# Products that nobody reads in the first sixteen shared-expert steps of a two-layer decoder

**Profiler page.** One profiled execution on the slowest core, in us unless ns is written; L12 is line 12 of the kernel. 1 busy time (PEld: TensorE's weight loads), 2 busy tenths in 40 slices (PEclk: granted clock), 3 DMA queues, 4 the chain that ended last, 5 costly groups with the idle time before them and its releaser, 6 DMA issues.

```text
span 1275.5 us, 24752 instructions
## 1 busy us (share of the span) xinstructions
PE 1130.9 (89%) x8485; PEld 940.2 (74%) x8485; DVE 866.8 (68%) x2092; ACT 486.8 (38%) x1127; POOL 541.8 (42%) x585
## 2 busy tenths in 40 slices
PE   6999998999988999996568889999998999999977
PEld 5898898888887888885457678887864666666644
DVE  4757778777677787868767545765534578888753
ACT  5542333332432433341223333333313556555521
POOL 1111222243243424334332235565663357777764
PEclk9999999999999999996678989999999999999999
DMA  5402010100101010010545768666651000100010
GB/s 168 153 2 92 1 43 1 51 19 27 47 14 56 19 56 19 30 36 18 178 154 167 215 127 172 106 112 106 112 100 50 10 9 26 34 18 18 18 34 17
DMA packets 73089, 84.02 MB, mean 66 GB/s; under 512 B 11768, under 2 KB 63064, under 8 KB 72968
## 3 DMA queue, kind: packets, MB, share of 16 engines
q1 hardware_dynamic: 56040, 60.67, 16.0%
q0 software_dynamic: 14592, 19.41, 9.0%
q10 hardware_dynamic: 2336, 2.36, 0.6%
HBM read 49.83 MB, written 32.58 MB: 65 GB/s over the span
## 4 chain that ended last, share of the span: by engine, by line
PE 44%; DVE 24%; DMA 11%; issue 8%; POOL 6%; ACT 5%; SPq 2%; DVEq 0%; POOLq 0%; ACTq 0%
PE bank L516 4%; PE bank L1503 4%; PE bank L518 4%; PE bank L517 4%; DMA xs<-xg,slot 3%; PE bank L577 3%; PE bank L2017 3%; DMA x_sh<-y_sb,xe 3%; DMA yt<-y_sb,xe 2%; PE bank L1998 2%; DVE at_lo L926 2%; PE bank L1447 2%; PE bank L2032 2%; PE bank L2049 2%; PE bank L565 2%
## 5 line engine op out<-in xcount | busy, mean ns | idle before, releaser
L743 ACT ACTIVATE qk<-bank,b_col 128x256 f32<-128x256 f32 x256 | 107.1, 471 | 217.9 <-PE bank L518 215.5
L416 POOL TENSOR_TENSOR probs<-shifted,rowinv 64x512 f32<-64x512 f32 x64 | 70.9, 1108 | 274.7 <-DVE rowinv L914 208.2
L516 PE MATMUL bank<-xt_hi,w_hi 128*128 128x256 f32 x512 | 152.5, 298 | 5.3 <-DVE w_lo L878 4.9
L517 PE MATMUL bank<-xt_lo,w_hi 128*128 128x256 f32 x512 | 146.2, 286 | 0.0
L518 PE MATMUL bank<-xt_hi,w_lo 128*128 128x256 f32 x512 | 146.1, 285 | 0.0
L759 ACT ACTIVATE at_hi<-bank,b_col 128x256 fp32r<-128x256 f32 x128 | 53.7, 471 | 135.2 <-PE bank L577 135.2
L516 PEld LDWEIGHTS bank<-xt_hi,w_hi 128*128 128x128 f32 x512 | 100.1, 195 | 6.5 <-issue 4.5
L1559 ACT ACTIVATE act_e<-bank 128x176 f32<-128x176 f32 x112 | 35.5, 317 | 176.5 <-PE bank L1449 176.4
L1891 POOL TENSOR_TENSOR k_bd<-qk_bd,bd_mask 128x512 f32<-128x512 f32 x64 | 67.2, 1055 | 79.0 <-PE bank L2017 67.2
L517 PEld LDWEIGHTS bank<-xt_lo,w_hi 128*128 128x128 f32 x512 | 99.9, 195 | 0.0
L518 PEld LDWEIGHTS bank<-xt_hi,w_lo 128*128 128x128 f32 x512 | 99.4, 194 | 0.0
(11 more groups left out here) (305 smaller groups left out, 3175.6 us busy)
## 6 DMA issues: line engine op xcount, KB each, us to landing
xe<-xs SPq DMA_DIRECT2D x80, 136.0 KB, 2.4
e_stage<-w_up SPq DMA_DIRECT2D x18, 352.0 KB
terms<-w_qkv SPq DMA_DIRECT2D x12, 512.0 KB, 5.1
down<-w_down SPq DMA_DIRECT2D x16, 176.0 KB
xs<-zero SPq DMA_DIRECT2D x17, 136.0 KB, 2.3
yt<-zero ACTq DMA_DIRECT2D x1, 2176.0 KB, 8.3
xin<-x SPq DMA_DIRECT2D x8, 256.0 KB, 3.4
terms<-w_o SPq DMA_DIRECT2D x4, 512.0 KB, 4.3
```

The costliest lines, as they stand in the source:

```text
L416: pool.tensor_tensor(probs[r, :, SEQ * s:SEQ * s + SEQ], expd[r, :, :], rowinv[r, :].unsqueeze(2).broadcast_to([SEQ, TC * GH, SEQ]), ALU.m ...
L516: nc.tensor.matmul(out, l_hi, r_hi, start=start, stop=False, skip_group_check=True)
L517: nc.tensor.matmul(out, l_hi, r_lo, start=False, stop=False, skip_group_check=True)
L743: ins = nc.scalar.activation(qk[:, par, hh, o, :], p_proj[hh % 2][:, o * TOK:o * TOK + TOK], ACT.Identity, bias=b_col[:, o, h:h + 1])
```

**Timings so far.**

| | before |
|---|---|
| median of 3 runs | 1281.09 us |
| lowest, highest | 1272.28, 1282.21 us |
| profiled execution | 1277.29 us |
| its span | 1275.5 us |
| mean granted TensorE clock | 0.963 |
| TensorE busy, products | 1130.9 us (89%) |
| VectorE busy | 866.8 us (68%) |

**Computes.**

```python
x = x + attention(layernorm(x))              # 16 heads of 128
x = x + wkv(w, u, layernorm(x), ctx)         # a recurrence over time
xt = layernorm(x)
g, u = split(xt @ shared_up.T); shared = (silu(g) * u) @ shared_down.T
cw = combine_weights(xt, gate_w)             # softmax, 2 of 4 groups, 4 of 16 experts
for e in range(16):
    out = out + cw[:, e:e+1] * (swiglu(xt @ up[e].T) @ down[e].T)
x = x + out + shared
... # layer 1: rotary attention with a filter over time, a scan's summary, a ternary product
```

**Patch.** Ahead of the first step TensorE computes eight products of a 128x128 by a 128x512 bf16 tile into bank 5, and in each of the steps 1 to 16 six such products between `up(s)` and the wait of `turn_act(s-1)`. No engine reads that bank in this stage and no semaphore is touched.

```diff
+        def keep_busy(n):
+
+            for _ in range(n):
+                nc.tensor.matmul(bank[5][:, :], T["ident16"][:, :], T["mask16"][:, :], start=True, stop=True,
+                                 skip_group_check=True)
+
         tail["g_transpose"](LAST - 1)
         tail["gate"](LAST - 1)
         tail["k_transpose"](LAST, NBLK)
+        keep_busy(8)
         for s in range(NSTEP + 2):
...
             if NSH + 2 <= s + 2 < NSTEP:
                 turn(source(s + 2))
+            if 1 <= s <= NSH // 2:
+                keep_busy(6)
             if 1 <= s < NSTEP + 1 and s != NSH:
                 turn_act(s - 1)
```

**Predicted.** VectorE and mixed-clock TensorE were taken to bound the first sixteen shared steps in turn, TensorE or transfers from about 694 us. Costs of 7.8 and 0.8 us against 8.5 us won gave 1280 us, between 1268 and 1293 in 8 of 10.

**After the run.** Run time went up by 0.63%.

| | before | after |
|---|---|---|
| median | 1275.99 us (19 runs) | 1284.37 us (19 runs) |
| lowest, highest | 1268.25, 1282.21 us | 1277.71, 1291.99 us |
| ratio after / before | | 1.0063, 95% interval 1.0042 to 1.0084 |
| span of the profiled execution | 1275.5 us | 1281.0 us |
| mean granted TensorE clock | 0.963 | 0.971 |

The change makes the kernel 0.63% slower, about 8 us. Two of the three runs whose median was 1281.09 us before the prediction (1281.09 and 1282.21 us) lie high among the nineteen that there are now; the ratio uses all of them.

What follows compares the result with a forecast made beforehand.

Steps and rivals of the forecast that it cites:

- a sum of about zero: Whole kernel: delays of 7.8 us and 0.8 us against 8.5 us won back from the clock, giving 1280 us.
- within 1%: Whole kernel: time changes by no more than 1% either way, chance 0.75.
- What a product costs: Added 512-column products on TensorE: 0.21 us each at the high clock, about 0.42 us at the low one.
- Which batches are paid for: Steps 7, 9, 10, 13, 14, 16, where nothing is waited for: 6 x 1.3 = 7.8 us, plus 0.8 us before the first step.
- what can be won is the low clock on the path ... 8.5 us: Shared steps without waits: 1.6 us a step between low and high clock, 8.5 us won in all.
- the long low stretch from 662 to 672 us: Low-clock stretch in the shared steps: clock staying high gives back some 4.5 us; four short ones 1 us or so each.
- The rival to the slow side: Shared steps: clock falls anyway, six steps pay 2.5 us each, about 1296 us; slower by over 1% had chance 0.14.
- The rival to the fast side: Shared steps: most products fall into waits and the clock stays high throughout, about 1270 us; no separate chance given.

**Why the prediction was wrong.**

The change added batches of six products nobody reads, so that TensorE's clock stays high, and the kernel became 0.63% slower, some 8 us. The main cause: seven of the sixteen batches, those of the steps 7 to 11, 13 and 16, delay the path (9.8 us of them stand on the chain of waits in both traces of the changed kernel, and the ten steps from 7 to 17 took 40.6 us with them and 34.4 us without). The low clock that they take away was worth less: 1.8 us of these steps in one execution of the kernel before and 5.7 us in another.

With batches in those seven steps alone the kernel was 0.85% slower (interval 0.53 to 1.17%). With batches only in the other nine and the eight products ahead of the first step no difference could be measured (0.18%, interval -0.10 to 0.46%). With twelve products instead of six in each step it was 1.46% slower. With all products at 16 columns instead of 512 it was 0.25% slower (0.00 to 0.50%).

- **The forecast was a sum of about zero**, 1280 us, 1 us below the 1281.09 us then known. The kernel came out 0.63% slower (0.42 to 0.84%). The chance of 0.75 stood on "within 1%", where the ratio lies, but the loss was missed. That 1284.37 us lies only 4 us from 1280 us is luck in part: the kernel before has a median of 1275.99 us over nineteen runs, 5 us below the start of the sum.
- **What a product costs** was right: 0.21 us at the high clock was predicted, 1.31 us for six were measured.
- **Which batches are paid for** was near in the sum, not in its terms. Six steps were named (7, 9, 10, 13, 14, 16) with 7.8 us, and 0.8 us ahead of the first step. The chain has seven batches: 8 and 11 as well, but not 14, with 9.8 us. As a part of that vanishes in waits behind them, the steps 7 to 17 grew by 6.2 us only, by one trace without these seven batches. The eight products at the start cost nothing in the changed kernel (3.74 us from the last transposes before them to the first step, with and without), and step 0, which now starts at the high clock, took 1.1 us instead of 1.9.
- **The step that failed is "what can be won is the low clock on the path ... 8.5 us".** The clock came back as it was said: granted 1.00 instead of 0.77 from 656 to 680 us. But the price of its absence was read from one execution of the kernel before. In that one the granted clock was 0.59 from 660 to 672 us, and the steps 7 to 17 took 40.1 us. In a second execution of the same kernel it was 1.00 there by itself, and they took 36.2 us. With the high clock held and the seven batches left out they took 34.4 us. So by these lengths the low clock was worth 5.7 us in the first execution and 1.8 us in the second, not 8.5 us; this is an estimate from one trace of each. Of the 4.5 us put down to "the long low stretch from 662 to 672 us", two steps of 3.7 and 3.0 us, there was nothing to win in the second, where these steps took 2.0 us each. Net, the change cost the steps 7 to 17 between 0.5 us (against the first) and 4.4 us (against the second). The Trainium skill, "TensorE: Matmul & The Clock Gate", section "What's actually happening", says of the start of a kernel that the number of products executed at the low clock differs from run to run; the two traces of one kernel here show such a difference in its middle.
- **The rival to the slow side** (the clock falls all the same, six steps pay 2.5 us each, 1296 us) did not happen: one batch of the seven ran partly at the low clock, 1.92 us. The loss came with the clock high.
- **The rival to the fast side** (most products fall into waits, 1270 us) was tried with the batches only where TensorE waited. The steps 7 to 17 were 1.8 us shorter than in the second trace of before, but the stretch behind step 17 was 1.6 us longer in that one trace, and the median showed no gain.

What stays open is where all of the 8 us lie. From the first shared step to the first routed transposes the two traces of the changed kernel took 119.3 us on average and the two of the kernel before 117.1 us (116.3 us with the one of 16 columns). That is 2 to 3 us of the 5 to 11 us that the interval allows. The routed stage behind it took 212.0 us against 208.6 us, so 3.4 us more, but single traces of one kernel differ by up to 4.3 us there. Nor do the runs exclude that the added instructions cost a few us by being in the stream: the two kernels in which no wide batch stands on the path have intervals that reach to 0.46 and 0.50%, 6 us. And the trace of before with the high clock came from one execution only, perhaps on another chip: how often the low stretch falls on these steps is not known.

**What to carry to other kernels.**

Products that only hold TensorE's clock cost little where it waits anyway, and their full length at most where it does not. A step of 2.05 us took 3.36 us with a batch and 3.67 us at the low clock: the batch wins 0.3 us where the clock would have been low, and loses 1.3 us where it would have been high. So leave it out of the steps that already run back to back. Ahead of waits that the trace showed the batches did no measurable harm here, but they brought no measurable gain either. Before the low clock is priced, look at it in two or three executions: the ten steps here differed by 4 us between two. And do not add up the pieces on the chain of waits as the price of an edit: 9.8 us on the chain made ten steps 6.2 us longer.

**What the runs showed of the hardware.**

- The same kernel with the same data was granted a clock of 0.59 in one execution and 1.00 in another over the same 12 us (660 to 672 us), and the ten steps around took 40.1 and 36.2 us. With the added products the stage repeated itself: 40.6 and 40.6 us.
- 104 products of 16 columns left the clock near where it was over the whole stage (0.79 from 612 to 694 us; 0.74 and 0.77 in the two traces of before), though it was 1.00 from 656 to 680 us; the same count with 512 columns brought it to 0.89, and 200 of them to 0.94.
